# A fused attention and mixture-of-experts kernel on 8 cores: wider feed-forward units, another loading order of the 0/1 matrices, and other pairs of quads

## Chip, cores and metric

The kernel runs on all 8 NeuronCores of one Trainium2 chip, every core with the same program. The metric is device time in microseconds (us) of the slowest core. "Line" means a line of the kernel file, as the profile numbers them.

## What is computed

The input x is 4 x 1024 x 128. The reference, cut to what matters here:

```
x = x + attention(layernorm(x)) ; x = x + ffn(layernorm(x))

attention (16 heads of 8): K, V = sums of k and v over all aligned blocks of 4, 8, ... 1024 tokens
    logits = q . K * scale where the block ends at or before the token
    one more logit: q . (sum of k over the tokens since the last multiple of 4)
    out = softmax(logits) . [V, tail of v];  out @ W_proj.T

ffn: scores = sigmoid(x @ gate_w.T)                      32 experts, 8 groups
     choose 4 groups, then 6 experts;  combine = normalized scores * 2.5
     h = relu(x @ up_w)**2 * combine                     32 experts x 64 hidden
     out = h @ down_w + relu(x @ shared_up)**2 @ shared_down    256 hidden, shared
```

## The kernel before

**Split.** Each pair of cores shares one of the 4 sequences; of its 8 tiles of 128 tokens a core owns every other one, 4 tiles. It also needs the other four for the block sums, so it loads all eight, two at a time: pair p = 0 to 3 holds tile p of its own and its neighbour.

**Order of work.** `work()` lists all tasks with a time estimate, an engine and what each needs; `plan()` runs a list scheduler over it, whose priorities are path lengths plus the numbers of `BIAS`, and gives `ORDER`, one list per engine, and `PLACE`, the PSUM banks of each task. `build()` emits each engine's list in that order with semaphore waits. An engine runs its list strictly in order, so a wait at its head holds everything behind it. The planner also puts filler matmuls on zeros (line 782) into TensorE's list.

**Prologue.** SP's queue loads x of pair 0, x of pairs 2 and 3 (one transfer), the small weights WSM, the up weights and the down weights (lines 549 to 553). ScalarE's queue loads x of pair 1, the constants CSTB, PLACES, ROWS and the biases (lines 620 to 624). CSTB holds four 128 x 128 0/1 matrices in bf16 (identity, tail selection, own and other selection) and two selections. VectorE takes means and variances (`stats`, `var`), GpSimd the inverse roots (`rstd`, line 575), VectorE applies them (`apply`, line 1012). TensorE multiplies by the selections (`xs`, lines 791 to 794), ScalarE copies the result to XALL (`xse`). From XALL come the projections (`tkv` line 829, `pj` line 802). PERM, [128, 4 groups, 4 parts, 128], is written by four ScalarE copies of PLACES (`perm`, line 642), each scaled by a column of `group_sel`. With it TensorE spreads the projected heads over four quads of 32 rows (`rep`, line 813, which also waits for ROWS), giving KA and QA.

**Attention.** The 4 own tiles form two windows: window 0 has tiles 0 to 2 (384 tokens), window 1 tile 3 (128 tokens). For each window and head group g a unit of scores is computed for two quads at a time: j = 2g takes quads 0 and 1, j = 2g+1 quads 2 and 3. `max` (lines 743, 747) is reduced by VectorE (`red`, line 1054) to a maximum per head; `exp` (lines 755, 760) goes through ScalarE's Exp (line 676) to PT; `pv` (line 769) multiplies by V.

**Feed-forward.** 18 chunks of 128 hidden units: chunks 16 and 17 are shared, 0 to 15 are the experts. For window 0 there are nine units of 2 chunks with 384 tokens, in a pair of banks each; for window 1 one unit of 2 chunks and four of 4 chunks with 128 tokens, in one bank each. A unit is `up` (line 905: three f32r matmuls per chunk), `relu` (707) and `sqa` (712) on ScalarE, then, except for the shared chunks, `wb` (line 912, one matmul per chunk, the expert weights spread to hidden units) and `had` (line 1097, the product on VectorE), and `dn` (line 923, one f32 matmul per chunk and tile, two records each). `up` of window w waits for XL of that window (`xle`, line 1085), `wb` for `cTe`. `fin` (line 1105) adds and the result is stored per window.

Of the kernel before, what the change touches and what calls it, by code (L numbers as in the profile page):

```python
# [33 lines left out]
WIN = (3 * P, P)  # L34

# [32 lines left out]
LANDING = (("x0", 4.8), ("x1", 0.5), ("cst", 0.8), ("xb", 0.8), ("wsm", 0.8), ("places", 0.5), ("rows", 1.3), ("bias", 0.6), ("up", 4.5), ("down", 4.0))  # L68


def work():
# [12 lines left out]
    put(("cste", 0), "act", act(4 * P), ("ld", "cst"))  # L84
    put(("identr", 0), "act", 0.2, ("ld", "cst"))
    put(("ghigh", 0), "act", 0.12, ("ld", "wsm"))
    put(("glow", 0), "dve", 0.11, ("ghigh", 0))
    put(("wpc", 0), "dve", 0.69, ("ld", "wsm"))
    for g in range(NG):
        put(("perm", g), "act", 0.61, ("ld", "places"), ("ld", "cst"))  # L90
    for p in range(SUPER):
        put(("stats", p), "dve", 0.4, ("ld", ("x0", "x1", "xb", "xb")[p]))
# [3 lines left out]
        put(("xs", p), "pe", 0.83, ("apply", p), ("cste", 0))  # L96
        put(("xse", p), "act", act(3 * P), ("xs", p))
    for h in range(2):
# [6 lines left out]
        for r in range(2):  # L105
            for t in "kq":
                eng = EVAC[h][t]
                put(("rep", h, t, r), "pe", 0.68 if eng == "act" else 0.46, ("low", h, t), ("perm", 2 * r + 1), ("ld", "rows"))
# [8 lines left out]
    for w in range(NW):  # L117
        n = WIN[w]
        put(("xc", w), "pool", 0.13 + n * 1.7e-3, ("apply", T0[w] + WT[w] - 1), ("split", 0, 3))
        for g in range(NG):  # L120
# [9 lines left out]
            put(("split", w, g), "pool", 0.48, ("mfin", w, g), ("mT",) + divmod(m - 2, NG) if m >= 2 else None)  # L130
# [34 lines left out]
        put(("cTe", w), "act", act(n), ("cT", w))  # L165
# [3 lines left out]
        for u in range(NU[w]):  # L169
            cols = len(UNITS[w][u]) * n  # L170
            put(("up", w, u), "pe", 3 * len(UNITS[w][u]) * fast(n) + 0.04, ("xle", w), *[("wlow", k) for k in range(PIECES)])
            put(("relu", w, u), "act", act(cols), ("up", w, u))
            put(("sqa", w, u), "act", act(cols) + 0.025, ("relu", w, u))
            if u:
                put(("wb", w, u), "pe", len(UNITS[w][u]) * fast(n) + 0.03, ("cTe", w), ("sel", 0), ("sqa", w, u))
                put(("had", w, u), "dve", dve(cols), ("wb", w, u))
            put(("dn", w, u), "pe", len(UNITS[w][u]) * WT[w] * f32mm(P), hidden(w, u), ("ld", "down"), ("oevac", w, 1))
        put(("fin", w), "dve", 0.26 * WT[w], ("dn", w, NU[w] - 1), ("x1", w), ("r2", w))
        put(("yst", w), "sp", 2.3, ("fin", w))
        if w == 0:  # L180
            put(("sel", 0), "pool", 1.85, ("ld", "cst"), ("split", 0, 3))
# [17 lines left out]
def banks(name):  # L199

    return 2 if name[0] in ("up", "wb") and name[1] == 0 else BANKS.get(name[0], 0)


def freed_by(name):

    if name[0] == "rep":
# [4 lines left out]

SUMS = {("oT", 0, 1): (6, "new"), ("oT", 1, 1): (6, "new"), ("dn", 0, 0): (7, "adds"), ("dn", 0, NU[0] - 1): (7, "shut"),
        ("dn", 1, 0): (6, "adds"), ("dn", 1, NU[1] - 1): (6, "shut")}
# [11 lines left out]
ARRAY = {"max": 0.5, "exp": 0.5, "xs": 0.75, "logits": 0.12, "vs": 0.02, "oT": 0.33, "aT": 0.33, "mT": 0.33, "cT": 0.33, "pv": 0.82, "rep": 0.85, "xcp": 0.85}  # L225
NARROW = {"up": 0.5, "wb": 0.5}
# [4 lines left out]
def array_share(name):  # L231

    return NARROW[name[0]] if name[0] in NARROW and name[1] else ARRAY.get(name[0], 1.0)


def beside(name, last):
# [6 lines left out]
READY = {"pe": 5.4, "act": 4.1, "dve": 3.5, "pool": 2.3, "sp": 3.0, "dma": 0.0}  # L243
BIAS = {
    ('aT', 0): 106.6, ('aT', 1): -27.4, ('aTe', 0): -100.3, ('ao', 0): 16.5, ('ao', 1): 26.5, ('apply', 0): 145.9, ('apply', 1): -4.4,
    ('apply', 2): -16.3, ('apply', 3): 77.9, ('cT', 0): -68.2, ('cT', 1): 76.3, ('cTe', 0): -17.1, ('cTe', 1): 27.3, ('comb', 0): 73.7,
    ('comb', 1): -27.0, ('dn', 0): -387.1, ('dn', 1): -137.2, ('et', 0): -61.2, ('exp', 0): 49.4, ('exp', 1): 46.4, ('expa', 0): 111.0,
    ('experts', 0): -54.3, ('experts', 1): -37.7, ('experts2', 0): -54.8, ('experts2', 1): 39.7, ('fin', 0): 33.6, ('fin', 1): -29.9,
    ('ghigh', 0): -95.3, ('glow', 0): 20.9, ('groups', 0): -10.2, ('groups', 1): 46.0, ('had', 1): -16.1, ('identr', 0): 227.9,
# [940 lines left out]
```

## Time and profile before

| | us |
|---|---|
| median of 3 runs | 108.74 (108.33 to 119.69) |
| the profiled execution, its own time | 109.01 |
| span of its slowest core, 5 | 107.2 |
| spans of the eight cores | 103.2 to 107.2 |
| TensorE busy on core 5 | 100.6 (94%) |
| VectorE busy | 67.1 (63%) |
| ScalarE busy | 59.2 (55%) |
| GpSimd busy | 20.5 (19%) |

Spans run from a core's first to its last instruction; the execution's time is 1.81 us longer than the longest. A busy TensorE is not one at its peak, as matmuls are pipelined and a matmul's record is longer than the distance to the next. "PEld" is the loading of weights, "PEclk" the granted clock of TensorE. In a timeline the columns are start, duration, engine, line, operation, output and input, shape, count, and in brackets the idle time before it with what ended it.

### The profile page before, as it was taken

Reading aid. Unit: us, or ns where it says so; the run is one execution under the profiler, and the core shown is the slowest. Engines: PE = TensorE matmul, PEld = TensorE weight load, DVE = VectorE, ACT = ScalarE, POOL = GpSimd, SP = SyncE. Lnnn points to the kernel's source line nnn. Section 1 sums busy time; section 2 is a strip of 40 time slices with the busy share of each in tenths; the row PEclk is TensorE's granted clock in tenths of the full one; section 3 lists DMA queues with packets and bytes.
Section 4 is the critical chain, followed back from the end, with each engine's and each line's share of the span. In section 5 each row is a group of like instructions: output and inputs, shape, how many; then the busy total and the mean of one; then the engine's idle time right before and its main releaser. Section 6 shows DMA issues by size and latency. Waiting matters only on the chain.

```text
span 107.2 us, 2662 instructions; the slowest of 8 cores (103.2 to 107.2 us)
## 1 busy us (share of the span) xinstructions
PE 100.6 (94%) x1012; PEld 81.6 (76%) x1012; DVE 67.1 (63%) x195; ACT 59.2 (55%) x103; POOL 20.5 (19%) x50
## 2 busy tenths in 40 slices
PE   5999199999999999989999999999999999999991
PEld 2369079978866555636587789999999999999990
DVE  5768022789999999599696343888814499700301
ACT  0530475545663657796888772687899996000000
POOL 6223200000063876914203011020000000000000
PEclk9999957999999999999999999999999999999999
DMA  2899960000000000000000000000000000000010
GB/s 86 145 310 309 322 241 0 6 3 0 0 0 6 0 0 6 0 3 0 6 0 9 0 0 6 0 0 3 0 6 0 0 0 0 6 0 0 0 73 24
DMA packets 1740, 4.21 MB, mean 39 GB/s; under 512 B 320, under 2 KB 1088, under 8 KB 1472
## 3 DMA queue, kind: packets, MB, share of 16 engines
q1 hardware_dynamic: 1008, 3.29, 9.3%
q10 hardware_dynamic: 720, 0.76, 3.4%
q8 instruction: 8, 0.13, 0.5%
q14 instruction: 4, 0.03, 0.1%
HBM read 3.79 MB, written 0.26 MB: 38 GB/s over the span
## 4 chain that ended last, share of the span: by engine, by line
PE 56%; DVE 5%; issue 2%; ACT 1%; DVEq 0%; ACTq 0%
PE ring L923 15%; PE ring L905 11%; PE ring L769 8%; PE ring L912 4%; PE ring L760 4%; PE ring L747 2%; PE ring L755 2%; PE ring L894 1%; ACT PT L676 1%; PE ring L844 1%; PE ring L863 1%; PE ring L743 1%; DVE MXR L1054 1%; PE ring L887 1%; DVE SCO L949 1%
## 5 line engine op out<-in xcount | busy, mean ns | idle before, releaser
L1054 DVE TENSOR_REDUCE MXR<-ring 128x2 f32<-128x256 f32 (+3 forms) x32 | 24.8, 818 | 2.5 <-PE ring L747 2.1
L676 ACT ACTIVATE PT<-ring 128x768 f32<-128x768 f32 (+1 forms) x24 | 20.5, 881 | 8.9 <-PE ring L760 8.5
L923 PE MATMUL ring<-WDN,HID 128*128 128x128 f32 x144 | 16.6, 275 | 0.0
L923 PEld LDWEIGHTS ring<-WDN,HID 128*128 128x128 f32 x144 | 16.4, 192 | 0.0
L1097 DVE TENSOR_TENSOR HID<-HID,ring 128x768 f32<-128x768 f32 (+1 forms) x12 | 9.6, 860 | 5.3 <-PE ring L912 5.3
L707 ACT ACTIVATE HID<-ring 128x768 f32<-128x768 f32 (+2 forms) x14 | 10.1, 719 | 2.3 <-PE ring L905 2.3
L905 PE MATMUL ring<-XH,WUH 128*128 128x384 f32 (+1 forms) x36 | 11.3, 314 | 0.0
L769 PE MATMUL ring<-PT,VA 128*32 128x128 f32 (+2 forms) x224 | 11.2, 323 | 0.0
L905 PE MATMUL ring<-XL,WUH 128*128 128x384 f32 (+1 forms) x36 | 11.0, 305 | 0.0
L905 PE MATMUL ring<-XH,WUL 128*128 128x384 f32 (+1 forms) x36 | 11.0, 305 | 0.0
L747 PE MATMUL ring<-KA,QA 30*128 30x128 f32 (+3 forms) x64 | 9.8, 379 | 0.0
L760 PE MATMUL ring<-QA,KA 32*128 32x128 f32 (+2 forms) x112 | 9.8, 300 | 0.0
L712 ACT ACTIVATE HID<-HID 128x768 f32<-128x768 f32 (+2 forms) x14 | 9.6, 743 | 0.0
L1105 DVE SCALAR_TENSOR_TENSOR Y<-ring,RVAR,X 128x128 f32<-128x128 f32 x4 | 1.2, 347 | 11.0 <-PE ring L923 11.0
L769 PEld LDWEIGHTS ring<-PT,VA 128*32 128x32 f32 x224 | 5.6, 109 | 3.0 <-issue 2.0
L602 POOL TENSOR_TENSOR MS<-MALL,zeros 128x12 fp32r<-128x12 f32 (+1 forms) x8 | 1.7, 210 | 30.5 <-DVE MALL L1061 30.5
L782 PE MATMUL ring<-zeros 128*128 128x256 bf16 x47 | 7.0, 279 | 0.0
L760 PEld LDWEIGHTS ring<-QA,KA 32*128 32x128 f32 x112 | 7.0, 190 | 0.0
L905 PEld LDWEIGHTS ring<-XH,WUH 128*128 128x128 f32 x36 | 6.8, 190 | 0.0
L905 PEld LDWEIGHTS ring<-XL,WUH 128*128 128x128 f32 x36 | 6.8, 190 | 0.0
L905 PEld LDWEIGHTS ring<-XH,WUL 128*128 128x128 f32 x36 | 6.8, 190 | 0.0
L775 PE MATMUL ring<-zeros 128*128 128x512 bf16 x13 | 5.7, 632 | 1.1 <-POOL zeros L562 1.1
(140 smaller groups left out, 177.1 us busy)
## 6 DMA issues: line engine op xcount, KB each, us to landing
HID<-in_up SPq DMA_DIRECT2D x1, 1152.0 KB, 11.3
WDN<-in_down SPq DMA_DIRECT2D x1, 1152.0 KB, 13.9
ROWS<-in_rows ACTq DMA_DIRECT2D x1, 320.0 KB, 14.0
WSM<-in_wsm SPq DMA_DIRECT2D x1, 272.0 KB, 6.4
X<-in_x SPq DMA_DIRECT2D x1, 256.0 KB, 5.7
out<-Y SPq DMA_DIRECT2D x1, 192.0 KB, 1.9
CSTB<-in_cst ACTq DMA_DIRECT2D x1, 146.0 KB, 5.8
X<-in_x ACTq DMA_DIRECT2D x1, 128.0 KB, 2.7
```

The source lines that it names most:

```text
L676: ins = act.activation(PT[:, m % NPT, 2 * (j % 2):2 * (j % 2) + 2, 0:cols], pair("exp", *k)[:, :, 0:cols], ACT.Exp, scale=SCALE)
L707: ins = act.activation(dst, src, ACT.Relu)
L712: ins = act.activation(hid(w, u), hid(w, u), ACT.Square)
L747: ins = pe.matmul(bank[:, b, at:at + cols], QA[Q * e:Q * e + R_MAX, g, P * i:P * i + P], KA[Q * e:Q * e + R_MAX, g, 0:cols], start=False, ...
L760: ins = pe.matmul(bank[:, b, at:at + nt], KA[Q * e:Q * e + Q, g, P * c:P * c + P], QA[Q * e:Q * e + Q, g, q0:q0 + nt], start=False, stop=T ...
L769: ins = pe.matmul(opsum[Q * e:Q * e + Q, t0:t0 + nt], VA[:, v0:v0 + Q], PT[:, PT_INDEX[w, g, n] % NPT, e, at:at + nt], start=(c == 0 and s ...
L775: pe.matmul(opsum, zeros_b[:, 0:P], zeros_b[:, :], start=True, stop=True)
L782: pe.matmul(ring[:, bank, 0:2 * P], zeros_b[:, 0:P], zeros_b[:, 0:2 * P], start=(state == "new"), stop=(state == "new"), skip_group_check= ...
L905: ins = pe.matmul(chunk_bank("up", w, u, n), wa[:, P * j:P * j + P], xa[:, window(w)], start=(m == 0), stop=(m == 2), skip_group_check=True)
L923: ins = pe.matmul(dsum[w][:, P * i:P * i + P], hid(w, u)[:, h0:h0 + P], WDN[:, j, :], start=(u == 0 and n == 0 and i == 0), stop=(u == NU[ ...
L1054: ins = dve.reduce_max(MXR[:, i, pair_heads(j)], pair("max", *k)[:, :, at:at + cols], AX.X)
L1097: ins = dve.tensor_tensor(dst, dst, weights, ALU.mult)
```

## The change

1. Feed-forward: units 0 to 2 of window 0 stay (chunks 16, 17 and 0 to 3, 384 tokens). For window 1 these chunks form two narrow units (16 and 17; 0 to 3; 128 tokens, kinds `upn`, `relun`, `sqan`, `wbn`, `hadn`). The other 12 chunks form six units of 2 chunks over all four tiles (512 tokens, a pair of banks). Their `up` waits for XL of both windows and their `wb` for CT of both. The hidden array is one tensor, chunk by 512 tokens, instead of two. Down matmuls of window 0 are `dn`, those of window 1 `dnn`; their number stays.
2. Loads: CSTA (own and tail selection, and a `places` of 128 columns; 384 bf16 columns, 96 KB) is second on SP's queue; CSTB (other selection, identity, expert selection; 80 KB) second on ScalarE's. x of pairs 2 and 3 is split into two transfers, one on each queue. PLACES as a tensor of its own and `group_sel` go.
3. PERM is cleared by GpSimd in its prologue, and six ScalarE copies of 128 columns (`SPREAD`) put `places` into the blocks that are not zero. The clearings of MS and CT leave the prologue and become planned GpSimd tasks (`msz`, `ctz`). The constants are copied to f32 half by ScalarE (`cste`), half by VectorE (`cstd`).
4. Quads: j even takes quads 0 and 2, j odd quads 1 and 3.
5. The planner gets the new tasks, other landing times, ready times and `BIAS` numbers, so the order of all engines is computed anew.

```diff
+EARLY = 3
+UNITS = ((NCH - 2, NCH - 1),) + tuple((2 * u, 2 * u + 1) for u in range(NCH // 2 - 1))
+NARROW_UNITS = (UNITS[0], sum(UNITS[1:EARLY], ()))
+NARROW_SUMS = NARROW_UNITS + UNITS[EARLY:]
+def unit_cols(u):
+    return WIN[0] if u < EARLY else TOKENS
+SPREAD = ((0, 0), (0, 2), (1, 1), (2, 0), (2, 1), (3, 2))
...
+    for u in range(NU):
+        n, k = unit_cols(u), stage(u)
+        cols, ready = 2 * n, [0] if u < EARLY else [0, 1]
+        put(("up", k, u), "pe", 6 * fast(n) + 0.04, *[("xle", w) for w in ready], *xl)
...
         def _(sp):
             sp.dma_start(X[:, 0:2, :], a["x"][:, 0:2, :]).then_inc(s_ld["x0"], 16)
-            sp.dma_start(X[:, 4:, :], a["x"][:, 4:, :]).then_inc(s_ld["xb"], 16)
+            sp.dma_start(CSTA[:, :], a["csta"]).then_inc(s_ld["ca"], 16)
+            sp.dma_start(X[:, 4:6, :], a["x"][:, 4:6, :]).then_inc(s_ld["x2"], 16)
             sp.dma_start(WSM[:, :], a["wsm"]).then_inc(s_ld["wsm"], 16)
...
-            pool.memset(MS[:, :, :, :].bitcast(f32), 0.0).then_inc(s_init, 1)
-            pool.memset(CT[:, :].bitcast(f32), 0.0).then_inc(s_init, 1)
+            pool.memset(PERM[:, :, :, :].bitcast(f32), 0.0).then_inc(s_perm, 1)
...
             act.dma_start(X[:, 2:4, :], a["x"][:, 2:4, :]).then_inc(s_ld["x1"], 16)
-            act.dma_start(CSTB[:, :], a["cst"]).then_inc(s_ld["cst"], 16)
-            act.dma_start(PLACES[:, :], a["places"]).then_inc(s_ld["places"], 16)
+            act.dma_start(CSTB[:, :], a["cstb"]).then_inc(s_ld["cb"], 16)
+            act.dma_start(X[:, 6:, :], a["x"][:, 6:, :]).then_inc(s_ld["x3"], 16)
             act.dma_start(ROWS[:, :], a["rows"]).then_inc(s_ld["rows"], 16)
...
                 elif kind == "perm":
-                    g, = k
-                    act.wait_ge(s_ld["cst"], 16)
-                    act.wait_ge(s_ld["places"], 16)
-                    ins = act.activation(PERM[:, g, :, :].rearrange("p a r -> p (a r)"), PLACES[:, :], ACT.Copy, scale=group_sel[:, g:g + 1])
+                    part, block = SPREAD[k[0]]
+                    act.wait_ge(s_ld["ca"], 16)
+                    act.wait_ge(s_perm, 1)
+                    ins = copy(PERM[:, :, part, :].rearrange("p g (e r) -> p g e r", r=Q)[:, :, :, HS * block:HS * block + HS], places)
...
-                quads = (2 * (j % 2), 2 * (j % 2) + 1)
+                quads = pair_quads(j)
...
+        pair_quads = lambda j: (j % 2, j % 2 + 2)
...
+                    tokens = window(1) if kind == "upn" else slice(0, unit_cols(u))
+                    bank = narrow_bank("upn", u)[0] if kind == "upn" else wide_bank("up", u)[0]
+                    for n, j in enumerate((NARROW_UNITS if kind == "upn" else UNITS)[u]):
                         for m, (wa, xa) in enumerate(((WUH, XH), (WUH, XL), (WUL, XH))):
-                            ins = pe.matmul(chunk_bank("up", w, u, n), wa[:, P * j:P * j + P], xa[:, window(w)],
-                                            start=(m == 0), stop=(m == 2), skip_group_check=True)
+                            ins = pe.matmul(bank[:, n, :], wa[:, P * j:P * j + P], xa[:, tokens], start=(m == 0), stop=(m == 2), skip_group_check=True)
...
+                elif kind == "cstd":
+                    dve.wait_ge(s_ld["cb"], 16)
+                    ins = dve.tensor_copy(CST[:, 2 * P:], CSTB[:, 0:2 * P])
```

## Rows read from the trace of the kernel before

**Rows 1.** Spans and granted clock of the cores.

```profile
core 0: 104.2 us, clock 1.000
...
core 5: 107.2 us, clock 0.984
core 6: 104.2 us, clock 0.984
core 7: 103.7 us, clock 0.984
```

**Rows 2.** Tile PERM on cores 5, 7, 6, 0 in turn: first and last start.

```profile
L813 PEld LDWEIGHTS ring<-COMPk,PERM x16: 186/192/203, 19.0 to 26.0; 128*128 128x128 f32 x16
...
L813 PEld LDWEIGHTS ring<-COMPk,PERM x16: 186/192/203, 14.1 to 21.1; 128*128 128x128 f32 x16
...
L813 PEld LDWEIGHTS ring<-COMPk,PERM x16: 186/191/203, 14.6 to 21.5; 128*128 128x128 f32 x16
...
L813 PEld LDWEIGHTS ring<-COMPk,PERM x16: 186/191/203, 16.0 to 22.9; 128*128 128x128 f32 x16
```

**Rows 3.** A stretch of core 6: length, busy by engine, granted clock, DMA share, GB/s.

```profile
43.40:46.80 3.40, 3.40 (x41) 1.30 (x33) 2.82 (x5) 1.35 (x3) 1.08 (x4) 0.52 0.00 0
```

**Rows 4.** Timeline of core 5, 12 to 14 us.

```profile
12.08 0.72 ACT L642 ACTIVATE PERM<-PLACES,CSTB 128x512 fp32r<-128x512 bf16 x1 [3.82 <-DMA PLACES<-in_places]
...
13.45 1.94 ACT L642 ACTIVATE PERM<-PLACES,CSTB 128x512 fp32r<-128x512 bf16 x3
...
13.66 1.92 PE L829 MATMUL ring<-WSM,XALL 128*128 128x256 f32 x4 [2.52 <-ACT XALL L625]
```

**Rows 5.** Timeline of core 7, the same line 829.

```profile
10.38 1.10 PE L829 MATMUL ring<-WSM,XALL 128*128 128x256 f32 x4
```

**Rows 6.** Transfers of core 5: KB each, us from issue to landing.

```profile
ROWS<-in_rows ACTq DMA_DIRECT2D x1, 320.0 KB, 14.0
WSM<-in_wsm SPq DMA_DIRECT2D x1, 272.0 KB, 6.4
X<-in_x SPq DMA_DIRECT2D x1, 256.0 KB, 5.7
...
CSTB<-in_cst ACTq DMA_DIRECT2D x1, 146.0 KB, 5.8
...
X<-in_x SPq DMA_DIRECT2D x1, 128.0 KB, 2.6
PLACES<-in_places ACTq DMA_DIRECT2D x1, 128.0 KB, 10.3
```

**Rows 7.** Chain that ended last, core 5: start, us, what.

```profile
71.43 5.32 PE ring L905 x30
...
78.86 2.63 PE ring L905 x24
...
91.41 13.46 PE ring L923 x120
```

**Rows 8.** Timeline of core 5, 0 to 3 us.

```profile
0.74 0.37 SPq L549 DMA_DIRECT2D X<-in_x  x1
...
1.14 0.74 POOL L567 MEMSET MS<- 128x768 f32 x1
...
2.14 0.45 ACTq L623 DMA_DIRECT2D ROWS<-in_rows  x1
```

**Rows 9.** Page of core 5: 40 slices of 2.68 us, granted clock and GB/s.

```profile
PEclk9999957999999999999999999999999999999999
...
GB/s 86 145 310 309 322 241 0 6 3 0 0 0 6 0 0 6 0 3 0 6 0 9 0 0 6 0 0 3 0 6 0 0 0 0 6 0 0 0 73 24
```

**Rows 10.** Timeline of core 5: XL of window 1.

```profile
70.57 0.28 DVE L1085 TENSOR_TENSOR XL<-ring,XH 128x128 fp32r<-128x128 f32 x1
```

**Rows 11.** Groups by line and shape, core 5: busy us, mean ns, idle before.

```profile
L1054 DVE TENSOR_REDUCE MXR<-ring 128x2 f32<-128x1024 f32 x8 | 9.7, 1222 | 2.3 <-PE ring L747 2.1
L676 ACT ACTIVATE PT<-ring 128x1024 f32<-128x1024 f32 x8 | 8.1, 1022 | 1.4 <-PE ring L760 1.3
```

**Rows 12.** Timeline of core 4, TensorE: one exp unit of window 1.

```profile
47.16 0.64 PE L760 MATMUL ring<-QA,KA 32*128 32x128 f32 x8
```

More of the change, by code:

```diff
@@ L168, in work @@
         put(("r2", w), "dve", 0.08, ("v2", w))
[L169 to L179, printed above, removed]
         if w == 0:
-            put(("sel", 0), "pool", 1.85, ("ld", "cst"), ("split", 0, 3))
+            put(("sel", 0), "pool", 1.85, ("ld", "cb"), ("split", 0, 3))
             for k in range(PIECES):
@@ new lines @@
+    ('ghigh', 0): 83.0, ('glow', 0): 96.1, ('groups', 0): -47.0, ('groups2', 0): -60.7, ('groups2', 1): -65.0, ('had', 2): 109.5,
+    ('high', 0): -39.2, ('high', 1): -89.0, ('identr', 0): -49.9, ('ld', 'ca'): 32.1, ('ld', 'cb'): -77.8, ('ld', 'down'): -105.0,
+    ('ld', 'up'): 2.7, ('ld', 'wsm'): 103.7, ('ld', 'x0'): 82.9, ('ld', 'x1'): -11.6, ('ld', 'x2'): 4.8, ('ld', 'x3'): 31.6,
+    ('logits', 0): -103.6, ('logits', 1): 170.9, ('low', 0): 54.8, ('low', 1): 69.4, ('mT', 0): -6.5, ('mT', 1): 125.2, ('madd', 0): -34.5,
@@ L442, in build @@
         X = sb("X", [P, 2 * SUPER, C])
-        CSTB = sb("CSTB", [P, 4 * P + 2 * (NG + NE)], bf16)
+        CSTA, CSTB = sb("CSTA", [P, 3 * P], bf16), sb("CSTB", [P, 2 * P + 2 * NE], bf16)
         ROWS = sb("ROWS", [P, 2 * BANK + 2 * P], bf16)
-        PLACES = sb("PLACES", [P, 4 * P], bf16)
         WSM = sb("WSM", [P, 4 * C + NE])
@@ L908, in _ @@
                     _, u = k
-                    wait_done("cTe", w)
                     wait_done("sel", 0)
-                    for n, j in enumerate(UNITS[w][u]):
-                        ins = pe.matmul(chunk_bank("wb", w, u, n), SEL[:, P * j:P * j + P], CT[:, window(w)], start=True, stop=True)
+                    if kind == "wb":
+                        wait_done("cTe", 0)
+                    if kind == "wbn" or u >= EARLY:
+                        wait_done("cTe", 1)
+                    tokens = window(1) if kind == "wbn" else slice(0, unit_cols(u))
@@ L913, in _ @@
+                    bank = narrow_bank("wbn", u)[0] if kind == "wbn" else wide_bank("wb", u)[0]
+                    for n, j in enumerate((NARROW_UNITS if kind == "wbn" else UNITS)[u]):
+                        ins = pe.matmul(bank[:, n, :], SEL[:, P * j:P * j + P], CT[:, tokens], start=True, stop=True)
                 else:
                     _, u = k
-                    wait_done(*hidden(w, u))
+                    chunks, units = (UNITS[u], NU) if kind == "dn" else (NARROW_SUMS[u], len(NARROW_SUMS))
@@ L919, in _ @@
                         wait_done("oevac", w, 1)
[L920 removed]
+                    for n, j in enumerate(chunks):
                         for i in range(WT[w]):
[L922 to L924 removed]
+                            t0 = P * (T0[w] + i)
+                            ins = pe.matmul(dsum[w][:, P * i:P * i + P], HIDT[:, j, t0:t0 + P], WDN[:, j, :],
+                                            start=(u == 0 and n == 0 and i == 0), stop=(u == units - 1 and n == len(chunks) - 1), skip_group_check=True)
                 ins.then_inc(S[kind], 1)
```

249 lines of the change are left out of this document (148 added, 101 removed).

## The prediction

> **What bounds the kernel now.** Read the spans of the cores first: the time is that of the slowest, core 5 with 107.2 us, while core 0 needs 104.2, core 6 104.2 and core 7 103.7 [rows 1]. The profiled execution took 109.01 us, 1.81 more than that span; the median of the runs shown is 108.74, 0.27 lower, and I go from the one to the other by that difference at the end.
>
> Next look for a common stage and see when each core reaches it. The spreading matmuls (line 813, the first users of PERM) start at 19.0 us on core 5, 14.1 on core 7, 14.6 on core 6, 16.0 on core 0 [rows 2]. From there to the end: 107.2 - 19.0 = 88.2 on core 5, 104.2 - 16.0 = 88.2 on core 0, 104.2 - 14.6 = 89.6 on core 6 and 103.7 - 14.1 = 89.6 on core 7. So one long stage of fixed length follows, and the cores differ by the prologue. The extra 1.4 us on cores 6 and 7 is a clock drop: between 43.4 and 46.8 us core 6 had a granted clock of 0.52 of full speed, that is 1.2 instead of 2.4 GHz [rows 3].
>
> What makes core 5 late is in its timeline: ScalarE sat idle 3.82 us until PLACES had landed, made a piece of PERM at 12.08, and only then copied XALL, so that TensorE, idle for 2.52 us, went on with line 829 at 13.66 [rows 4]. On core 7 the same line 829 began at 10.38, and its 813 came 3.7 us after it; on core 5 5.3 us after it [rows 2, 4, 5]. (After the idle stretch the granted clock fell to 0.5 in slice 6 and 0.7 in slice 7 of the page [rows 9]; the difference is 1.6.) An issue takes 0.37 to 0.45 us, the first of a queue at 0.74 [rows 8], so the second stands at 1.2, the third at 1.6 and the fourth at 2.1. PLACES, third on ScalarE's queue, took 10.3 us for its 128 KB [rows 6].
>
> The end is TensorE alone: 30 wide up matmuls in 5.32 us, 24 narrow ones in 2.63, and 120 records of line 923 without a pause in 13.46 up to 104.87 [rows 7]. ScalarE and VectorE are done well before it.
>
> **Prologue.** Removed: the 128 KB of PLACES, the 146 KB of CSTB and 4 PERM copies of 512 columns; three of these took 1.94, so 0.65 each, 2.6 together. Added: CSTA (96 KB, second on SP's queue), a CSTB of 80 KB (second on ScalarE's), 6 copies of 128 columns on ScalarE, the 0.3 us copy cstd on VectorE and the clearing of PERM on GpSimd. PERM no longer needs a transfer of its own, so the 3.82 us wait goes.
> - When does CSTA land? x0 was issued at 0.74 and took 2.6, so it landed at 3.3 [rows 6, 8]. The bytes of CSTA and CSTB, 176 KB, at the 145 GB/s of the second slice [rows 9] need 1.2 us more: 4.5 at the earliest. CSTB of before, in the same place of its queue, landed at 1.2 + 5.8 = 7.0: the other end. I take 5.5, as the amount is 176 KB instead of 402.
> - x2 is 128 KB of the former 256, issued one place later; with x3 it is 256 KB. From 4.5 on at 145 and then 310 GB/s that is 6.0; the former 256 KB landed at 1.2 + 5.7 = 6.9. VectorE takes the statistics of x2 before it applies pair 1, so xs(1), its xse and line 829 follow 2.5 us or so behind: 9.0, against 10.38 on core 7 (7.0 to 9.5 are the ends without and with the wait for x2).
> - WSM goes from third to fourth on SP's queue, so it is issued 0.45 later; it landed at 1.6 + 6.4 = 8.0 on core 5, with 32 KB less ahead of it now. Its users (829) wait until 9.0 anyway; if it comes as late as 9.5 this costs 0.5. The loads of up and down shift by as much, and their users on ScalarE (from 28 us) and TensorE have more than 10 us of slack.
> - The clearing of PERM: the 768 elements of MS took 0.74 [rows 8], so 2048 take 2.0 in proportion. It starts at 1.14 in the place of MS and CT, ends at 3.1, before x0 has landed; the first rstd on GpSimd is after that. The clearings of MS and CT go to GpSimd's idle time later; behind them stand split and rstd, and they cost at most the 0.74 if they fell badly, 0 as I take it.
> - Six copies at 0.3 are 1.8 us (ends: 1.2, and 3.9 at the 0.65 of the former ones). They lie between 5.9 and 7.7, while ScalarE has nothing but xse(0). What queues behind them is that xse; up to 0.5 us late, hidden in part by the wait for pair 1.
> - cstd stands in VectorE's order and waits for CSTB: statistics and apply queue behind it. It lands with CSTA, so 0.3 on the way to apply(1), inside the 9.0.
>
> From line 829 to line 813 3.7 us stay as on core 7 (TensorE has matmuls all the way): 813 at 12.7, with 0.3 for the slower of the cores 13.0; ends 12.0 and 15.0. For core 5 that is 19.0 - 13.0 = 6.0 us less. The gain is in the slowest core, and every median of before holds such a core, as the median is within 0.3 of this execution.
>
> **Feed-forward.** For chunks 4 to 15 a matmul of 384 columns and one of 128 become one of 512. There are 12 chunks with 3 up and 1 wb matmul each: 48 pairs. A wide one costs 5.32 / 30 = 0.177 with a few others between, and 0.1735 start to start; a narrow one 2.63 / 24 = 0.110 [rows 7]. For 512 columns: 384 columns are 0.160 at full clock, so 0.0135 is overhead, and 512 give 0.213 + 0.0135 = 0.227; in proportion they would be 0.231. Saved: 48 x (0.1735 + 0.110 - 0.227) = 2.7 us, 2.5 in proportion. The narrow one is dear because its weight load, not its 128 columns (0.053), sets the pace. The down matmuls, 144 records before, stay 144. For wb, whose rows I do not show, the same prices are taken.
>
> The 0.110 of the narrow matmul agrees with the Trainium skill, "TensorE: Matmul & The Clock Gate", section "LDWEIGHTS", where a load of P columns takes P / 1.2 ns, 107 for 128. Its section on the back-to-back gap gives N / 2.4 + 2.5 ns, 216 ns for 512 columns; by it the saving would be 3.2 us. The 384-column rows are 11 ns above that formula, so I do not use it.
>
> What hides the new waits: the wide units need XL of window 1, written at 70.57 to 70.85 [rows 10]. Before it TensorE had 18 up matmuls of window 0, that is just the three early units (18 x 0.1735 = 3.1 us); they are untouched. Six wide units are 36 x 0.227 = 8.2 us of TensorE, from 71.4 to 79.6, so cT of window 1 (before at 78.6) is done when the first wide wb is due. ScalarE: relu and square of 1024 columns at 1.02 each, as an exp of that size [rows 11]; from 71.4 it has about 17.8 us of work and ends near 89.5, and VectorE's six products at 1.2, as a reduction of 1024 columns [rows 11], and the small ones end near 90. Without that cover TensorE would wait; but it has 3.9 us of wb and 16.1 of down matmuls left at 82, and each wide unit feeds 0.45 + 1.8 = 2.25 us to it against 1.22 on VectorE. So what is late next is still TensorE: -2.7, with ends -2.0 and -3.2.
>
> **Quads.** The number of matmuls, columns and bytes is the same; only which row groups stand together changes. On core 4, 8 exp matmuls of two quads took 0.64, issued in pairs; units of the other pair beside them do not stretch them [rows 12]. No row shows quads 0 and 2 together. Independent groups give 0. The ends are +1.0 and -1.0: two units of the other parity beside each other are what the attention stage lives on, and the order of all work is planned anew. I take 0.
>
> **Sum.** 109.01 - 6.0 - 2.7 = 100.3 without a clock drop. Now the cores are all early, like 6 and 7, and two of the early ones had the 1.4 us drop. With 8 cores of nearly equal prologue it is enough that one has it: +1.4, 101.7. Less 0.27 for the median: 101.4.
>
> **The rivals.**
> - No drop (the new order leaves no weak stretch, or it hits a core that has room): 100.0. For it: cores 0 and 5 passed without one. Against: 2 of the 4 cores looked at had one.
> - ROWS becomes the gate of line 813, which also waits for it. It is issued at 2.14 [rows 8] and took 14.0 us on core 5, 16.1 [rows 6]. Nothing shortens its own 320 KB. If it lands at 15.5 to 16, 813 starts there: 3.0 less than 19.0 instead of 6.0, so 109.01 - 3.0 - 2.7 = 103.3, and 103.0 for the median. For it: only 66 KB go away ahead of it. Against: the wait for PLACES behaved like a load whose packets shared with the large up load, and ROWS came after it; with WSM and up one place later on SP's queue, ROWS runs beside WSM or the first half of up and lands near 13. The Trainium skill, "DMA: Bandwidth & Descriptors", section "Queues, rings and completion order", says that each engine takes turns between queues a packet at a time; by that ROWS shares with what stands beside it, not with its bytes, and lands at about 13 or, one load late, 15.
> - The prologue does not gain (CSTA lands at 7.0, the copies are dear): 813 as on core 7, 14.1, plus 1 for the copies, 15.1: 103.8 with the drop.
> - Slower: the squares of the wide units go right behind their relus. Each unit holds a pair of banks, of which there are three, and TensorE has no narrow units left to fill with. Then ScalarE's 17.8 us stand in the open against 10.6 of up and the rest: 7.2 idle, and after it a half-clock stretch of 3.4 us [rows 3] costs 1.7, together 8.9: 100.3 + 8.9 - 0.27 = 108.9, and 110.3 with the drop. It decides from 8.7 us of idle time between 71 and 91 on. Against it: in the trace of before ScalarE does relus first and TensorE never pauses there.
>
> **How the numbers follow.** The forecast with the drop 0.48, no drop 0.27, ROWS 0.12, poor prologue 0.08, slower or about as before 0.05. The predicted time is 101.4. The low end is no drop with the better ends (12.0 for line 813, -3.0): 99.0; the high end holds the ROWS and the prologue case, 103.8. A measurement of this kernel tells about 2% (2.2 us) from no change: faster 0.95, same 0.03, slower 0.02.
>
> **What would show it.** PERM copies on ScalarE before 8.5 us on all cores, line 829 near 9.0, 813 between 12 and 14 everywhere, spans of the cores within 2 us of each other; 512-column matmuls at 0.227 and TensorE without a pause from 71 minus 6 on; from line 813 to the end 85.5, or 86.9 where a half-clock stretch stands. Wrong, if ScalarE waits for another transfer, if 813 waits for ROWS, if the stage after 813 is not 2.7 shorter, or if TensorE pauses between the first wide unit and the last down matmul.

## The result and the profile after

The changed kernel took 104.26 us (median of 4 runs, 103.78 to 108.75), the kernel before 108.53 beside it: a ratio of 0.961, 95% interval 0.952 to 0.969. That is 4% faster, and 2.9 us more than the 101.4 that were forecast, just above the range. Times and medians below are of all executions of a kernel; the ratios leave out executions in which cores of a die ran at a lower clock. In some executions single cores spend 17 us at half clock, and the experiments ask why.

First the spans and granted clocks, in the profiled execution of 103.78 us; the answer to [rows 1].

```profile
core 4: 100.4 us, clock 1.000
core 5: 101.5 us, clock 0.983
core 6: 102.0 us, clock 0.983
```

Between the fastest and the slowest core lie 1.9 us (100.1 to 102.0); before it was 4.0 (103.2 to 107.2). Now where the common stage begins: the spreading matmuls, line 876 now, on cores 6 and 5, as in [rows 2].

```profile
L876 PEld LDWEIGHTS ring<-COMPk,PERM x16: 186/192/200, 16.4 to 23.4; 128*128 128x128 f32 x16
...
L675 ACT ACTIVATE PERM<-CSTA x6: 292/293/293, 4.8 to 5.8; 128x128 fp32r<-128x128 bf16 x6
L613 POOL MEMSET PERM<- x1: 1805/1805/1805, 1.1 to 1.1; 128x2048 f32 x1
...
L876 PEld LDWEIGHTS ring<-COMPk,PERM x16: 186/192/204, 14.4 to 21.4; 128*128 128x128 f32 x16
```

They start at 16.46 us on core 6 and at 14.40 to 15.02 on the seven others, where 12.7 to 13.0 were forecast. The wait for PLACES is gone: PERM is complete at 6.1 us on core 6 and 7.2 on core 5, and six copies take 1.29 us. From there to the end it is 102.0 - 16.46 = 85.5 us on core 6 and 100.4 - 14.84 = 85.6 on core 4; core 5, with a half-clock stretch of 3.41 us in the attention stage, needs 101.5 - 14.4 = 87.1. The forecast had 85.5 and 86.9. So in this execution the whole miss lies ahead of line 876. The timeline of core 6 shows where:

```profile
9.97 0.23 ACT L695 ACTIVATE WGB<-WSM 128x32 fp32r<-128x32 f32 x1 [3.66 <-DMA WSM<-in_wsm]
9.97 0.29 DVE L1095 TENSOR_REDUCE wmean<-WSM 128x1 f32<-128x128 f32 x1 [1.44 <-DMA WSM<-in_wsm]
10.10 0.85 ACT L675 ACTIVATE XALL<-ring 128x384 f32<-128x384 f32 x2
...
10.78 0.24 DVE L1078 BATCH_NORM_AGGREGATE MV<-STATS 128x2 f32<-128x6 f32 x2
...
11.05 0.84 PE L899 MATMUL ring<-WSM,XALL 128*128 128x128 f32 x4 [2.01 <-ACT XALL L675]
...
11.69 1.92 PE L892 MATMUL ring<-WSM,XALL 128*128 128x256 f32 x4
```

Read it against [rows 4]. It is the same picture with another transfer: ScalarE idle for 3.66 us until WSM has landed, then one small instruction (ghigh, line 695), and only behind it the two copies of XALL, though xs(1) had ended at 8.4. On VectorE wpc waits for WSM at the head of its list too, and the aggregates of pairs 2 and 3 stand behind it. TensorE, idle for 2.01 us, goes on at 11.05. Line 892 (829 before) is at 11.69, on core 5 at 11.11; forecast was 9.0. On core 6 TensorE's clock then fell from 2.4 to 1.2 GHz, at 11.44 us, behind that idle time:

```profile
11.44:14.85 3.41, 3.41 (x11) 2.78 (x10) 1.98 (x8) 0.96 (x2) 1.24 (x2) 0.50 1.00 306
```

That is the window 11.44 to 14.85, with busy times of PE, PEld, DVE, ACT, POOL, then the clock: 0.50. It makes core 6 the last. Idle time of that length does not decide it alone: TensorE was idle for 2.33 us at the same place on core 7 of experiment 1, and its clock stayed at 2.4 GHz there. WSM's landing, in the list of transfers of core 6 [rows 6 has core 5 of before]:

```profile
ROWS<-in_rows ACTq DMA_DIRECT2D x1, 320.0 KB, 10.4
WSM<-in_wsm SPq DMA_DIRECT2D x1, 272.0 KB, 7.8
...
CSTA<-in_csta SPq DMA_DIRECT2D x1, 96.0 KB, 3.1
```

Issued at 2.10, WSM landed at 9.9; over the 8 cores it took 7.4 to 8.0 us, against 6.4 on core 5 of before. ROWS landed at 12.5: no gate of line 876.

The end, as in [rows 7], from the chain of core 6:

```profile
68.85 8.36 PE ring L973 x36
...
81.65 1.39 PE ring L984 x6
...
87.52 12.12 PE ring L996 x108
99.67 0.35 DVE Y L1188
```

36 wide up matmuls (512 columns) in 8.36 us, most of them 0.226 to 0.236 start to start; forecast were 8.2 and 0.227. TensorE has no idle time from there to the last down matmul. The groups by line and shape of core 5 give ScalarE's and VectorE's prices for 1024 columns, put at 1.02 and 1.22 before:

```profile
L1172 DVE TENSOR_TENSOR HID<-HID,ring 128x1024 f32<-128x1024 f32 x6 | 6.9, 1216 | 0.3 <-PE ring L984 0.3
L763 ACT ACTIVATE HID<-HID 128x1024 f32<-128x1024 f32 x6 | 6.1, 1046 | 0.0
L758 ACT ACTIVATE HID<-ring 128x1024 f32<-128x1024 f32 x6 | 5.9, 1024 | 0.4 <-PE ring L973 0.4
```

### The profile page after: what moved, and what is told of

Its sections match the earlier page's. It is cut to its first block, busy times and chain, and to the rows that moved or that the text cites. A ratio compares the mean times of both kernels' runs of the same rounds, so it can differ in the third digit from the quotient of the medians.

```text
span 102.0 us, 2553 instructions; the slowest of 8 cores (100.1 to 102.0 us)
## 1 busy us (share of the span) xinstructions
PE 96.1 (94%) x955; PEld 75.5 (74%) x955; DVE 66.9 (66%) x193; ACT 56.5 (55%) x99; POOL 22.4 (22%) x51
## 4 chain that ended last, share of the span: by engine, by line
PE 60%; ACT 2%; issue 1%; DVE 1%; ACTq 0%
PE ring L996 16%; PE ring L973 13%; PE ring L831 9%; PE ring L822 4%; PE ring L984 4%; ACT PT L726 2%; PE ring L817 2%; PE ring L809 2%; PE ring L907 1%; PE ring L957 1%; PE ring L926 1%; PE ring L939 1%; PE ring L805 1%; PE ring L935 1%; PE ring L950 1%
## 5 line engine op out<-in xcount | busy, mean ns | idle before, releaser
L996 PE MATMUL ring<-WDN,HID 128*128 128x128 f32 x144 | 16.8, 275 | 0.0
L1172 DVE TENSOR_TENSOR HID<-HID,ring 128x1024 f32<-128x1024 f32 (+1 forms) x8 | 8.7, 1148 | 2.6 <-PE ring L984 2.6
L973 PE MATMUL ring<-XH,WUH 128*128 128x512 f32 (+2 forms) x24 | 8.8, 367 | 0.0
L758 ACT ACTIVATE HID<-ring 128x1024 f32<-128x1024 f32 (+1 forms) x9 | 8.3, 952 | 0.5 <-PE ring L973 0.4
L763 ACT ACTIVATE HID<-HID 128x1024 f32<-128x1024 f32 (+1 forms) x9 | 8.5, 980 | 0.0
L973 PE MATMUL ring<-XH,WUL 128*128 128x512 f32 (+2 forms) x24 | 8.4, 349 | 0.0
L973 PE MATMUL ring<-XL,WUH 128*128 128x512 f32 (+2 forms) x24 | 8.3, 348 | 0.0
L641 POOL TENSOR_TENSOR WUL<-HID,WUH 128x384 fp32r<-128x384 f32 x6 | 5.9, 1012 | 0.0
L844 PE MATMUL ring<-zeros 128*128 128x256 bf16 x38 | 5.9, 275 | 0.0
L817 PE MATMUL ring<-ROWS 32*128 32x128 bf16 (+1 forms) x48 | 5.5, 242 | 0.1
L817 PEld LDWEIGHTS ring<-ROWS 32*128 32x128 bf16 x48 | 2.2, 91 | 4.1 <-ACT PT L726 1.6
## 6 DMA issues: line engine op xcount, KB each, us to landing
WDN<-in_down SPq DMA_DIRECT2D x1, 1152.0 KB, 14.4
```

The lines of the kernel that those rows point to most:

```text
L641: ins = pool.tensor_tensor(WUL[:, cols], WUP[:, cols], WUH[:, cols].bitcast(f32), ALU.subtract)
L758: ins = act.activation(dst, src, ACT.Relu)
L763: ins = act.activation(units, units, ACT.Square)
L817: pe.matmul(spaced(bank, b, own_at, P), KS[Q * e:Q * e + Q, :], repeated(QS[Q * e:Q * e + Q, :], len(own_at)), start=True, stop=False, ski ...
L973: ins = pe.matmul(bank[:, n, :], wa[:, P * j:P * j + P], xa[:, tokens], start=(m == 0), stop=(m == 2), skip_group_check=True)
L996: ins = pe.matmul(dsum[w][:, P * i:P * i + P], HIDT[:, j, t0:t0 + P], WDN[:, j, :], start=(u == 0 and n == 0 and i == 0), stop=(u == units ...
```

## The experiments

Twelve runs, two of which repeat a version, in three groups (1 to 4, 5 to 8, 9 to 12), each group on a chip of its own with the kernel before beside it (107.55, 108.91 and 109.07 us median). "Start of 876" is the start of the first repetition (spreading) matmul.

**1. The changed kernel again.**

> The changed kernel again, as the reference of this call. Theory: every core begins the spreading matmuls of PERM between 14.3 and 15.1 us (16.4 where the clock fell in the prologue), 85.5 us from there to the end, 87.0 where a half-clock stretch stands later; 103.5 to 104.5 us. Rival (the first result was a favourable execution): starts spread by more than 2.5 us as before the change, and 106 or more.

Measured: 109.25 us (107.92 to 110.74, 5 runs) against 107.55, 4.7 us above the range expected. On this chip the change brought nothing. The start of 876 was 14.0 to 15.2 us, as in the first profile, and a core whose clock did not fall still needs 85.6 from there, so neither the theory nor the rival holds. What is new is in the spans of the cores:

```profile
core 0: 107.2 us, clock 0.920
core 1: 107.4 us, clock 0.921
core 2: 102.2 us, clock 0.983
core 3: 100.5 us, clock 1.000
```

And the same core 0 in two windows:

```profile
30.00:43.00 13.00, 12.70 (x166) 7.53 (x165) 11.28 (x21) 8.83 (x13) 9.45 (x18) 1.00 0.01 2
43.06:60.13 17.07, 17.07 (x183) 10.18 (x179) 8.97 (x16) 7.93 (x12) 2.36 (x10) 0.50 0.01 2
```

The clock falls 28.3 us behind the start of 876 in the attention stage, where before the change it also fell, for 3.4 us [rows 3]; here it stays at 1.2 GHz for 17.07 us. That costs 107.2 - 14.8 - 85.5 = 6.9 us. All five executions had such a core; of the four of the first measurement one did (108.75).

**2. The order alone.** In ScalarE's list ghigh goes behind xse(1), in VectorE's wpc and glow behind apply(3).

```
+move("act", ("ghigh", 0), ("xse", 1))
+move("dve", ("wpc", 0), ("apply", 3))
+move("dve", ("glow", 0), ("wpc", 0))
```

> Only the place of three tasks in two lists: ghigh (waits for WSM) goes behind xse(1) on ScalarE, wpc and glow (wait for WSM) behind apply(3) on VectorE. Theory A (what stands behind a wait at the head of a list pays): XALL is copied near 8.5 instead of 9.63, the first projection starts at the landing of WSM, 9.5 to 9.9, instead of 10.6 to 11.0, xs(2) can follow at once; the spreading starts 0.9 to 1.2 us earlier (13.4 to 13.9), TensorE idles under 0.7 us and its clock does not fall there; the time falls by 1.0 to 2.0 us. Rival B (the landing of WSM by itself sets the prologue, all behind it is a fixed chain): spreading 0 to 0.3 us earlier, time the same.

Measured: 108.32 us (103.07 to 109.05, 4 runs). The start of 876 moved to 13.4 to 14.9 (median of the cores 13.9 against 14.9), but three of four executions had a core at 106.4 to 107.3 with clock 0.92, so the median of the time shows little of it. The starts came 1.1 us earlier in the median, as theory A had it, but four of the eight lie behind its 13.9, and the time did not fall as expected. On these four TensorE now waits for the landing of WSM itself, 1.1 to 1.6 us and not under 0.7. Core 1:

```profile
10.71 0.68 PE L910 MATMUL ring<-WSM,XALL 128*128 128x128 f32 x4 [1.59 <-DMA WSM<-in_wsm]
```

**3. ROWS on the other queue.** The ROWS load goes from ScalarE's queue to SP's, behind WSM.

```
 sp.dma_start(WSM[:, :], ...)
+sp.dma_start(ROWS[:, :], a["rows"]).then_inc(s_ld["rows"], 16)
...
-act.dma_start(ROWS[:, :], a["rows"]).then_inc(s_ld["rows"], 16)
```

> Only the load of ROWS moves from ScalarE's queue to SP's, behind WSM and ahead of up, so that it does not share the engines with WSM. Theory (WSM is late because 320 KB of ROWS come in beside it): WSM lands 0.8 to 1.3 us earlier (8.4 to 8.9 instead of 9.4 to 9.9), the spreading starts as much earlier, ROWS lands before 11. Rival (WSM is late because it is the fourth of its queue, issued at 2.1): it lands within 0.3 us of before and nothing moves.

Measured: 101.82 us, ratio 0.943 (0.929 to 0.956). Core 3, transfers:

```profile
ROWS<-in_rows SPq DMA_DIRECT2D x1, 320.0 KB, 7.6
WSM<-in_wsm SPq DMA_DIRECT2D x1, 272.0 KB, 6.6
```

WSM took 6.0 to 7.2 us to land (mean 6.7), against a mean of 7.8 in experiment 1. The Trainium skill, "DMA: Bandwidth & Descriptors", section "Queues, rings and completion order", says that a DMA engine takes a packet from each queue in turn; by that WSM shares the engines with a ROWS on another queue and not with one behind it on its own, and the two means agree with it. The single cores scatter more than the means differ (6.9 to 8.2 in experiment 1). The start of 876 came to 13.2 to 14.3. In four of the five executions no core had a mean clock under 0.98, which was not expected; in the fifth, of 114.27 us, all four cores of one die were low (0.825 to 0.960).

**4. Both edits.**

> Both edits. If both theories hold, WSM lands near 8.6, XALL is ready at 8.5, projection at 8.7, spreading at 12.5 to 13.0, which is what the prediction had (12.7 to 13.0); time 101.5 to 102.5 us. If only the order counts, as e1_order; if only the transfer counts, as e2_rows_sp.

Measured: 102.09 us, ratio 0.946 (0.937 to 0.956), and 102.49 when it ran again in the third group, with 12.6 to 14.1 for the start of 876. The timeline of core 6:

```profile
8.79 0.49 ACT L686 ACTIVATE XALL<-ring 128x384 f32<-128x384 f32 x1 [1.90 <-PE ring L868]
9.56 0.49 ACT L686 ACTIVATE XALL<-ring 128x384 f32<-128x384 f32 x1 [0.29 <-PE ring L868]
9.95 0.22 ACT L706 ACTIVATE WGB<-WSM 128x32 fp32r<-128x32 f32 x1
...
10.15 0.68 PE L910 MATMUL ring<-WSM,XALL 128*128 128x128 f32 x4
```

XALL is copied as soon as xs is done, ghigh comes after it, and TensorE's idle time of 2.01 us on core 6 is gone.

**Where did the 17 us stretches go?** Versions 3 and 4 differ from 1 and 2 in the prologue, but also in ScalarE's instruction stream, which has one DMA issue less. In the timelines of ScalarE there is a difference of 0.33 us ahead of one exponential, 25 us behind the start of 876. Experiment 1, core 0:

```profile
39.68 3.11 ACT L726 ACTIVATE PT<-ring 128x768 f32<-128x768 f32 x4 [0.84 <-PE ring L822]
```

and experiment 3, core 0:

```profile
38.73 3.12 ACT L726 ACTIVATE PT<-ring 128x768 f32<-128x768 f32 x4 [0.51 <-PE ring L822]
```

The releaser named is TensorE in both; but in the first the semaphore wait ended at 39.30 and the ACTIVATE began only at 39.68, with nothing between; in the second it began 0.05 us after its wait. All eight cores of the changed kernel and of experiments 1 and 2 have 0.82 to 0.84 there, those of 3 and 4 have 0.50 to 0.52. The kernel before has no such pause either (0.50 or 0.51 on all eight cores); its core 0:

```profile
40.53 1.51 ACT L676 ACTIVATE PT<-ring 128x768 f32<-128x768 f32 x2 [0.50 <-PE ring L760]
```

Two kernels separate stream and start.

**5. One instruction less on ScalarE, old prologue.**

```
 sp.dma_start(WDN[:, :, :], a["down"])...
+sp.dma_start(BIASES[:, :], a["e_bias"].partition_broadcast(P))...
-act.dma_start(BIASES[:, :], a["e_bias"].partition_broadcast(P))...
```

> The changed kernel with the load of BIASES moved from ScalarE's queue to the end of SP's (nothing else; the ROWS load stays on ScalarE's, so WSM still shares the DMA engines with it). Theory A (the long half-clock stretches of 17 us come with a pause of ScalarE ahead of an exponential of the scores some 25 us behind the first repetition; the pause is tied to where that instruction stands in ScalarE's stream, and one instruction fewer removes it): the first repetition starts as in the changed kernel (14.4 to 15.0 us, WSM lands at 9.5 or later), the idle time ahead of that exponential is 0.50 us instead of 0.82, no core shows a 17 us stretch at half clock, and the time is 103 to 103.5 us. Theory B (what ROWS and WSM do at the start, or where the repetition starts, decides on the long stretches): they stay in one or two cores of most executions, and the time is 106 to 109 us.

Measured: 103.74 us (101.92 to 104.2, 4 runs). WSM took 6.8 to 8.4 us, the start of 876 stayed at 13.9 to 15.2 (17.1 on a core whose clock fell at 12.4), and the idle time is 0.51:

```profile
38.90 3.11 ACT L726 ACTIVATE PT<-ring 128x768 f32<-128x768 f32 x4 [0.51 <-PE ring L822]
```

No core in four executions had a mean clock under 0.98. So theory A holds against B; the time is 0.2 us above its range.

**6. One instruction more on ScalarE, new prologue.**

```
-act.activation(first[:, :], zeros[:, 0:1], ACT.Exp)
+act.activation(first[0:64, :], zeros[0:64, 0:1], ACT.Exp)
+act.activation(first[64:P, :], zeros[64:P, 0:1], ACT.Exp)
```

> The version with the ROWS load on SP's queue, with ScalarE's first, idle activation issued as two (64 partitions each), so that ScalarE's stream is again as long as the changed kernel's from there on. Theory A (position in ScalarE's stream): the idle time ahead of the exponential some 25 us behind the first repetition is 0.82 us again, a 17 us stretch at half clock is back in one or two cores of most executions, and the time is 105 to 108 us though the repetition starts as early as with ROWS on SP's queue alone (13.2 to 14.3). Theory B (the start decides): as that version, 101.5 to 102.5 us, idle time 0.50 us and no 17 us stretch.

Measured: 103.51 us (102.78 to 109.75, 5 runs), ratio 0.959 (0.943 to 0.975). The start of 876 was 13.3 to 15.4, as WSM took up to 8.3 us here. The pause is back on all eight cores (0.82 or 0.83); core 0:

```profile
38.61 3.12 ACT L727 ACTIVATE PT<-ring 128x768 f32<-128x768 f32 x4 [0.83 <-PE ring L823]
```

and two of five executions had a core that was held for long (108.0 us at clock 0.905; 104.5 and 103.4 at 0.951). The pause came and went with the stream as forecast by A; but the stretches came back more seldom than A said ("most executions"), and the time lies below its 105 to 108.

Where there is no trace, the mean clock of a core tells of long stretches: 0.951 is 10 us at half clock, 0.92 is 17. Of the 18 executions of the four versions with the pause 11 had a core at 0.951 or less. Of the 34 of the versions without it (experiments 3 to 5, 7 to 9, 11 and 12) 2 had, those of 114.27 and 112.17 us, and in both all four cores of a die were low, which no other of these executions shows. On single chips it is 8 of 9 with the pause against 1 of 9 without it (experiments 1 to 4), and 2 of 5 against 0 of 12 (5 to 8). The kernel before is in neither count: without the pause, one of its 21 executions beside the experiments had a core at 0.908, the other three of its die at 0.984 or more, and two had one at 0.952, as two of the four in experiment 10 (0.952 and 0.953). So the long stretches come far more often with the pause, but they are possible without it, and the chip counts too (the same code had 1 in 4 and 5 in 5). No two versions that differ in the pause alone ran on one chip; that the pause, and not something else which the shorter stream changes, brings the stretches is the likely reading and not shown by itself. What speaks for it: from 13 to 60 us ScalarE's idle times in experiment 2 (core 4) and experiment 9 (core 0), which differ in that one DMA issue, agree within 0.03 us except at this exponential.

**7. The old quads.** On top of both edits, units of quads 0, 1 and 2, 3.

```
-pair_quads = lambda j: (j % 2, j % 2 + 2)
+pair_quads = lambda j: (2 * (j % 2), 2 * (j % 2) + 1)
...
```

The slices of heads and of PT follow it.

> The version with both edits (ROWS on SP's queue; ghigh behind xse(1), wpc and glow behind apply(3)), with the units of scores made of quads 0, 1 and 2, 3 again as before the change. Theory of the prediction (the choice of quads costs and brings nothing): 102.1 us within 1 us, and the stage from the first repetition to the feed-forward takes 51.8 us in an undisturbed core. Rival (the quads pairing spares VectorE or ScalarE a wait in the attention stage): that stage is longer by 0.5 us or more and the time 102.6 to 103.5 us.

Measured: 101.87 us, ratio 0.947 (0.931 to 0.963). The stage from 876 to the end took 85.3 us as in experiment 4, and so this part of the change brings nothing that shows here.

**8. The wide matmuls in two.** On top of both edits, each up and wb matmul of 512 columns past the third unit as 384 and 128. This kernel does not give the right output. Each chunk's two pieces open their sums in the same bank, one inside the other; that this leaves the up products incomplete is argued, not shown. Instructions, shapes and moves are all there.

```
+pieces = ((0, WIN[0]), (WIN[0], TOKENS)) if kind == "up" and u >= EARLY else ...
+for a0, b0 in pieces:
+    ins = pe.matmul(bank[:, n, a0:b0], ...)
...
```

> The version with both edits, with each up and wb matmul of 512 columns past the third unit issued as one of 384 and one of 128 columns on the same tiles and banks. Theory (the feed-forward gains because fewer, longer matmuls waste less between them, and nothing else in it is late): the whole gain is given back, the stage from the feed-forward's first matmul to the end is longer by 2.2 to 3.2 us, and the time is 104.3 to 105.3 us. Rival (the gain comes from evictions of VectorE and ScalarE on four tiles at once, half as many instructions): the stage is longer by under 1 us, and the time is 102 to 103.1 us.

Measured: 104.47 us, ratio 0.969 (0.957 to 0.982). From the first up matmul to the end 99.66 - 59.53 = 40.1 us on core 1, against 96.40 - 58.93 = 37.5 with both edits: +2.7. In the chain of core 1 the wide part, as 72 matmuls, is

```profile
65.82 10.38 PE ring L986 x72
```

2.0 us longer than the 8.36 of the 36; the rest, 0.7, would be the 12 wb matmuls. The evictions are still on 1024 columns in this kernel, so the gain comes from TensorE's count, as forecast.

**9. Order on the old prologue without the pause.** Experiments 2 and 5 together.

> The changed kernel with ghigh behind xse(1), wpc and glow behind apply(3), and the BIASES load moved to the end of SP's queue, so that ScalarE's stream has the length at which no pause was seen; ROWS stays on ScalarE's queue. Theory (the wait for WSM at the head of the lists costs by itself, and it did so in the first order experiment too, only hidden behind the long half-clock stretches): WSM lands at 9.5 us as before, the repetition starts at 13.4 to 14.5 us (14.45 to 15.2 where nothing is reordered), no stretch of 17 us at half clock, and the time is 102 to 103 us. Rival (the reorder only moves the wait, since tkv and tq need WSM too): the repetition starts at 14.3 us or later in most cores and the time is 103.5 us or more.

Measured: 102.60 us (101.52 to 103.69, 4 runs); WSM took 7.3 to 8.4 us, the start of 876 was 13.6 to 14.4, and no core had a mean clock under 0.98. This is the fourth corner of a square of kernels without the pause. Median start of 876 over the cores: 14.5 with neither edit (experiment 5), 13.8 with the order alone (9), 13.8 with ROWS moved alone (3), 13.5 with both (4). This square goes over three chips. Experiments 1 to 4 are the same square on one chip, as the start of 876 lies ahead of the pause: 14.9, 13.9, 13.8 and 13.5. Either way the edits overlap: 0.7 each and 1.0 together in the one, 1.1 each and 1.4 together in the other.

**10. The kernel before, order alone.** perm(0), which waits for PLACES, behind xse(1) in ScalarE's list.

```
+move("act", ("perm", 0), ("xse", 1))
```

> The kernel before the change with one edit: in ScalarE's order perm(0), which waits for PLACES, stands behind xse(1) and no longer ahead of xse(0). Theory (what made the old prologue late is the place of the wait in the order, more than the late landing): xse(0) and xse(1) run at 8.8 to 10.0 us in each core, the repetition of the latest core starts at 16.0 to 17.5 us instead of 19.0, and the time is 105.5 to 107.5 us. Rival (the repetition waits for the PERM copies themselves, so that the landing alone decides): it still starts at 18.5 us or later where PLACES lands at 12 us, and the time is 108 to 109 us.

Measured: 107.94 us (106.16 to 110.25) against 109.07. The start of the spreading matmuls came to 14.5 to 17.0 us, where it had been 14.1 to 19.0 [rows 2]. On the latest core, 7, it was 17.0 although the PERM copies began at 12.01, as late as on core 5 of before [rows 4]:

```profile
10.45 0.49 ACT L634 ACTIVATE XALL<-ring 128x384 f32<-128x384 f32 x1 [0.39 <-PE ring L803]
11.62 0.49 ACT L634 ACTIVATE XALL<-ring 128x384 f32<-128x384 f32 x1 [0.69 <-PE ring L803]
12.01 2.54 ACT L651 ACTIVATE PERM<-PLACES,CSTB 128x512 fp32r<-128x512 bf16 x4
```

So on the latest core at most 2 of the 5 us by which it stood behind the earliest were the place of the wait in the list. Both cores had a half-clock stretch there, from 13.80 in the one and 10.64 in the other. On cores without one, whose copies began at 10.7 to 11.5, the start was 16.0 to 16.8 before and 15.6 to 16.5 here. The latest start is as expected; the copies of XALL come later on this core than the 8.8 to 10.0 expected, as CSTB landed late too, and the time is 0.4 us above its range. The 1.1 us of median are within the scatter of the executions.

**11. Fewer idle matmuls.** On top of both edits, three instead of nine idle matmuls of 256 columns ahead of xs(0).

```
+ORDER["pe"][0] = ("fill", 3, 6, "new")
```

> The version with both edits, with three instead of nine of the idle matmuls of 256 columns between TensorE's warm-up and xs(0). Theory (in that version the start of xs(0), 6.5 to 7.8 us, is set by these matmuls, as XN is there at 6.5 and in some cores the clock rises late): xs(0) starts at 6.3 to 7.2 us, the repetition at 12.7 to 13.5 us, the time is 101.3 to 101.8 us. Rival (the clock rises later or falls again because the engine does less ahead of xs(0)): the repetition of some core starts at 14 us or later and the time is 102.5 us or more.

Measured: 101.42 us (101.04 to 101.9, 4 runs), with both edits alone 102.49 on the same chip. Core 3:

```profile
5.59 0.49 PE L856 MATMUL ring<-zeros 128*128 128x256 bf16 x3
6.47 0.46 PE L866 MATMUL ring<-CST,XN 128*128 128x128 f32 x2 [0.39 <-DVE CST L1100]
```

Here xs(0) waits for VectorE's copy of CST (cstd) and not for TensorE's own warm-up; its start was 6.5 to 7.3 us, in the median 0.3 earlier than in experiment 12. The start of 876 was 12.7 to 13.8 on seven cores, 14.7 on core 2, whose WSM took 8.2 us, and its median over the cores is 13.5, against 13.6 in experiment 12. So the prologue hardly moved, and the 1.1 us of the time come from elsewhere: cores without a clock fall need 98.6 to 98.8 us in the median here and 98.7 to 98.9 there, but in all five executions of experiment 12 the last core had a fall (100.2 to 100.8 us in four of them), and here that is so in one of four. Whether fewer idle matmuls make the falls rarer, four executions can't tell. Its median is the lowest of all versions, by 0.4, which is within the scatter.

**12. Both edits once more.**

> The version with both edits (ROWS on SP's queue; ghigh behind xse(1), wpc and glow behind apply(3)) once more, beside the one with fewer idle matmuls on the same chip: 102.1 us within 0.7 us, the repetition at 13.0 to 14.0 us, no 17 us stretch at half clock.

Measured: 102.49 us (102.02 to 102.6, and once 112.17, with all four cores of a die at clock 0.833 to 0.926), as told in 4.

## Why the prediction was right and where it was wrong

- **The stage after 813** (85.5, or 86.9 with a half-clock stretch): right, 85.5 and 87.1, with the pause of 0.33 us in it.
- **Feed-forward, -2.7:** right in mechanism, and in sum within 0.2 (88.2 before, 85.5 with the pause, 85.3 without it); a wide matmul costs 0.226 to 0.236 start to start, and experiment 8 gives 2.7 back. By the formula of the Trainium skill, "TensorE: Matmul & The Clock Gate", section "Back-to-back issue gap", it would have been 216 ns and a sum of 3.2; the trace does not agree, the steps of the 36 are at 226 ns or above, and the measurement decides.
- **Quads, 0:** right within the scatter (experiment 7).
- **PERM's copies, the clearing, CSTA:** right. CSTA landed at 1.2 + 4.3 = 5.5 on core 5, the six copies took 1.29 (1.8 forecast, inside the ends), the clearing 1.80 (2.0 forecast). cstd is small as forecast, but TensorE waits for it ahead of xs(0) on some cores, 0.89 us on core 4 of the changed kernel, a wait that the forecast did not have.
- **The step that failed** is "It landed at 8.0 ...; its users (829) wait until 9.0 anyway; if it comes as late as 9.5 this costs 0.5". WSM came at 9.5 to 10.1, and 829 is not its first user. ghigh and wpc are, and in the new order they stand ahead of both xse copies and of the aggregates of pairs 2 and 3. So line 829 was at 11.1 to 11.7 instead of 9.0: the price was 2, not 0.5. From there to line 876 it was 3.3 us on core 5, not 3.7, which gives back 0.4. The sum on a core without a fall is +1.7, seen as 14.4 to 15.0. The prediction asked what is queued behind the wait for CSTB, and not behind the one for WSM; its own sign of being wrong, "if ScalarE waits for another transfer", came true. That WSM landed 1.5 to 2.1 later than 8.0 is in part ROWS beside it on the other queue (mean 7.8 us to land, 6.7 with ROWS behind it). Undoing both took 1.0 to 1.4 of the 1.7 (the squares in experiment 9). The rest is the start of xs(0): in experiment 4 it began at 6.5 to 7.8 us, and on seven of eight cores line 876 came 6.2 to 6.4 behind it. What sets that start is only in part known: six idle matmuls less gave 0.3 (experiment 11).
- **The term of the clock, +1.4,** was mis-sized twice. In the profiled execution the fall of the slowest core was not at 43 us but at 11.44, behind TensorE's idle 2.01 us: 16.46 against 14.4 to 15.0, +1.6. With it 16.46 + 85.5 + 1.8 outside the span = 103.8; without it core 1, with the fall that was forecast, would have been the last at 101.6 + 1.8 = 103.4. And in the attention stage it can be 17.07 us long and cost 6.9, for which [rows 3] had no sign: that makes the changed kernel's time jump between 103.8 and 110.7.
- **The rivals.** ROWS did not gate: it landed at 12.5 on core 6, ahead of 16.46. "Poor prologue" named 103.8 and meets the number by luck, as its way (CSTA late, copies dear) did not come. Squares behind relus did not come: TensorE did not pause in the feed-forward.

What stays open: why one instruction in ScalarE's stream makes a pause of 0.33 us, and what besides the pause decides whether a core stays at 1.2 GHz for 3.4 or for 17 us. Cores 0 and 3 of experiment 1 have the same work and the same pause (4.77 and 4.76 us of busy TensorE in the 5 us ahead); one fell at 43.06 and the other did not. No kernel was made that fills TensorE's idle time there.

## What to carry to other kernels

When a transfer moves one place back in its queue, look up all instructions that wait for it, and where each stands in its engine's list; the price is set by what is queued behind the first of them, not by the user with the most work. Put an instruction that waits for a transfer behind those that don't, even where the plan says that the data will be there. A gain of 4 us can be eaten by one long stretch at half clock on one of eight cores: look at the clock of each core in several executions before a change is called a gain or a loss.

## What was not expected of the hardware

- ScalarE began an ACTIVATE 0.38 us after its semaphore wait had ended, with no instruction between (idle time ahead of it 0.82 to 0.84 against 0.50 to 0.52), on all eight cores, and one instruction more or less early in its stream switched this on and off (experiments 1, 3, 5, 6).
- TensorE's clock stayed at 1.2 GHz for 17.07 us while the engine was busy all the time (17.07 of 17.07 us), at a cost of 6.9; 11 of 18 executions of versions with that pause had a core at a mean clock of 0.951 or less, against 2 of 34 of the other versions, and 1 of 21 of the kernel before.
- The same load of 272 KB took a mean of 7.7 us to land over 40 cores with 320 KB issued on the other queue 0.04 us after it, and 6.9 over 56 cores with the 320 KB behind it on its own queue; single cores lie between 6.0 and 8.6 in both.
